# Transformer block and cross-attention network on one core: weights and set-up of the last loop made during the loop ahead of it

## The diff under test

The three blocks between the loops are gone. A new class, LastPrepared, owns the tiles of the last loop's constants, and the cross-attention, which was written out image by image before too, gets a background function on each engine that does one piece in an image: the loads at steps -1, 2 and 6, one column of the bias share on TensorE in each of steps 3 to 18, one piece of 256 columns of w1 or w2 in each of steps 19 to 42 (scale and high part on ScalarE, low part on GpSimd), the small set-up of the second network on VectorE in steps 4 to 31, its transposes at step 50, and the gram and quad matmuls in steps 54 to 59. The raw weights lie in the tile that the first three pairs of x take at step 60. The scaling of pieces is in place, on ScalarE; before, VectorE scaled and split whole weights. In the last loop the presets of GpSimd move into step 1, and on VectorE hidden_of and attended_of of the older pairs come ahead of normalise3. Of the diff, the long list of tiles and semaphores and the single passes of the second network's set-up, which are the same instructions as before, are left out.

```diff
-def prepare_projections(nc, parent, specs, scalars):
...
+class LastPrepared:
+
+
+
+
+    def __init__(self, nc, stack, work_stack):
+        sc = Scope(nc, stack, "last_")
+        ws = Scope(nc, work_stack, "lastw_")
+        self.R, self.RU = HB + 1, HB + 2
+        R, RU = self.R, self.RU
+        self.F = FF // P
...
+        self.x = sc.sb("x", [P, 6, 2, TT * D])
+        flat = self.x[:].rearrange("p n b d -> p (n b d)")
+        self.raw1 = flat[:, 0:KT * 2 * FF].rearrange("p (k n) -> p k n", k=KT)
+        self.raw2 = flat[:, KT * 2 * FF:KT * 2 * FF + self.F * D].rearrange("p (k n) -> p k n", k=self.F)
+        self.w1_hi, self.w1_lo = (sc.sb(n, [P, KT, 2 * FF], F16) for n in ("w1_hi", "w1_lo"))
+        self.w2_hi, self.w2_lo = (sc.sb(n, [P, self.F, D], F16) for n in ("w2_hi", "w2_lo"))
...
+    def chunks(self):
+
+
+        return [(1, k, c) for k in range(KT) for c in range(0, 2 * FF, D)] + [(2, f, 0) for f in range(self.F)]
+
+    def piece(self, chunk):
+        which, k, c = chunk
+        raw, hi, lo = ((self.raw1, self.w1_hi, self.w1_lo), (self.raw2, self.w2_hi, self.w2_lo))[which - 1]
+        return raw[:, k, c:c + D], hi[:, k, c:c + D], lo[:, k, c:c + D]
-def cross_attention(nc, pre, x1, context, x2):
+def cross_attention(nc, pre, last, w, ff, ff_norm, consts, x1, context, x2):
...
-            run_steps(eng, emit, ahead=3, behind=3, unroll=B)
+        def run(eng, emit, background=None):
+
+            for t in range(-3, B + 3):
+                if background:
+                    background(t)
+                emit(t, t)
...
+        SHARE, CHUNKS = 3, 3 + COLUMNS
+        TURN, FORMS = 50, 54
...
-                run(sp, emit)
+                def background(t):
+                    if t == -1:
+                        with nc.allow_non_contiguous_dma(reason="small vectors, once"):
+                            sp.dma_start(last.gain[:], per_partition(ff_norm["g"])).then_inc(q["raw_in"], 16)
+                            sp.dma_start(last.bias[:], per_partition(ff_norm["b"])).then_inc(q["raw_in"], 16)
+                            sp.dma_start(last.raw1, ff["w1"].rearrange("(k p) n -> p k n", p=P)).then_inc(q["raw_in"], 16)
+                    if t == 2:
+                        with nc.allow_non_contiguous_dma(reason="small vectors, once"):
+                            sp.dma_start(last.raw2, ff["w2"].rearrange("(k p) n -> p k n", p=P)).then_inc(q["raw_in"], 16)
+                            nw1, nb1, nw2, nb2 = last.norms
+                            loads = [(last.ident[:], consts["ident"]), (last.b1[:], per_partition(ff["b1"])),
+                                     (nw1[:], per_partition(w["norm1_w"])), (nb1[:], per_partition(w["norm1_b"])),
+                                     (nw2[:], per_partition(w["norm2_w"])), (nb2[:], per_partition(w["norm2_b"])),
+                                     (last.b1_wide[:], on_all(w["fc1_b"])),
+                                     (last.f5[0:HB], w["fc2_w"].rearrange("d r -> r d")), (last.f5[HB:R], w["fc2_b"].unsqueeze(0)),
+                                     (last.w3_wide[:], on_all(w["norm3_w"], R)),
+                                     (last.gam[:, 0], on_all(w["gamma1"], 64)), (last.gam[:, 1], on_all(w["gamma2"], 64))]
+                            loads += [(last.fc1[:, k, :], w["fc1_w"][:, k * P:(k + 1) * P].rearrange("r p -> p r")) for k in range(KT)]
+                            loads += [(last.w2_wide[:, i * D:(i + 1) * D], on_all(w["norm2_w"])) for i in range(TT)]
+                            loads += [(last.b2_wide[:, i * D:(i + 1) * D], on_all(ff["b2"])) for i in range(TT)]
+                            for tile, dram in loads:
+                                sp.dma_start(tile, dram).then_inc(q["consts_in"], 16)
+                            assert len(loads) == 12 + KT + 2 * TT
+                    if t == 6:
+                        sp.wait_ge(q["zero_out"], 1)
+                        sp.dma_start(last.g6[R:RU], w["norm3_b"].unsqueeze(0)).then_inc(q["late_in"], 16)
+                        sp.dma_start(last.b2_row[HB:R], w["norm2_b"].unsqueeze(0)).then_inc(q["late_in"], 16)
+                    if t == 58:
+
+                        sp.wait_ge(q["back_lo_out"], 1)
+                        sp.dma_start(last.back_all[8:8 + R], last.back_lo[0:R]).then_inc(q["back_placed"], 16)
+                        sp.dma_start(last.back_all[40:40 + RU], last.back_lo[32:32 + RU]).then_inc(q["back_placed"], 16)
+                    if t == 60:
+                        sp.wait_ge(q["lo_out"], len(chunks))
+                        for n in range(3):
+                            sp.dma_start(last.x[:, n], x2[2 * n:2 * n + 2].rearrange("b p n -> p b n")).then_inc(q[f"x_in{n}"], 16)
+
+                run(sp, emit, background)
+                sp.wait_ge(q["back_placed"], 32)
...
+                def background(t):
+                    if t == SHARE:
+                        pe.wait_ge(q["raw_in"], 16 * 4)
+                    if SHARE <= t < SHARE + COLUMNS:
+                        c = t - SHARE
+                        for k in range(KT):
+                            ins = nc.tensor.matmul(w1_share_ps[:, c:c + 1], last.raw1[:, k, c * P:(c + 1) * P], last.bias[:, k:k + 1],
+                                                   start=k == 0, stop=k == KT - 1)
+                        ins.then_inc(q["share_done"], 1)
+                    if t == TURN:
+                        pe.wait_ge(q["set1"], 4)
+                        for i, rows in enumerate((last.f5_c, last.g6)):
+                            for k in range(KT):
+                                ins = nc.tensor.transpose(turn_ps[:, i, k, :], rows[:, k * P:(k + 1) * P], ident[0:32, 0:32])
+                        ins.then_inc(q["turned"], 1)
+                    if FORMS <= t < FORMS + RU:
+                        a = t - FORMS
+                        if a == 0:
+                            pe.wait_ge(q["set4"], 1)
+                        for k in range(KT):
+                            ins = nc.tensor.matmul(gram_ps[:, a, :], last.gt_wide[:, k, a, :], last.gt[:, k, 0:RU], start=k == 0, stop=k == KT - 1)
+                        ins.then_inc(q["gram_done"], 1)
+                        if a < R:
+                            for k in range(KT):
+                                ins = nc.tensor.matmul(quad_ps[:, a, :], last.ft_wide[:, k, a, :], last.ft[:, k, 0:R], start=k == 0, stop=k == KT - 1)
+                            ins.then_inc(q["quad_done"], 1)
...
                 def sums(t, j, u):
                     if u == 0:
                         hold(pe, s["recip_out"], t)
+                        background(t)
                     pe.wait_ge(s["exp_out"], Q * t + u + 1)
...
+                def background(t):
+                    n = t - CHUNKS
+                    if n == 0:
+                        act.wait_ge(q["share_done"], COLUMNS)
+                        nc.scalar.activation(last.gain64[:], last.gain[:], ACT.Copy, scale=SW).then_inc(q["gain_out"], 1)
+                        act.wait_ge(q["gain_out"], 1)
+                    if 0 <= n < len(chunks):
+                        raw, hi, lo = last.piece(chunks[n])
+                        which, k, c = chunks[n]
+                        nc.scalar.activation(raw, raw, ACT.Copy, scale=last.gain64[:, k:k + 1] if which == 1 else SW).then_inc(q["scaled_out"], 1)
+                        act.wait_ge(q["scaled_out"], n + 1)
+                        nc.scalar.activation(hi, raw, ACT.Copy).then_inc(q["hi_out"], 1)
...
                     if prep:
                         high_z(t + 1, j + 1)
                         high_context(t + 1, j + 1)
+                    background(t)
                     if cur:
                         exp(t, j, 0)
                         exp(t, j, 1)
...
+                    if t == SHARE + COLUMNS:
+                        dve.wait_ge(q["share_done"], COLUMNS)
+                        dve.wait_ge(q["consts_in"], 16 * (12 + KT + 2 * TT))
+                        F = last.F
+                        nc.vector.tensor_tensor(last.bias_g[:], w1_share_ps[:, F:2 * F], last.b1[:, F:2 * F], ALU.add)
+                        nc.vector.tensor_tensor(last.b1[:, 0:F], w1_share_ps[:, 0:F], last.b1[:, 0:F], ALU.add).then_inc(q["bias_out"], 1)
+                        dve.wait_ge(q["bias_out"], 1)
+                        nc.vector.tensor_scalar(last.bias_a[:], last.b1[:, 0:F], SZ * SW, None, ALU.mult)
+                    if t == TURN:
+                        dve.wait_ge(q["turned"], 1)
+                        nc.vector.tensor_copy(last.ft[:], turn_ps[:, 0])
+                        nc.vector.tensor_copy(last.gt[:], turn_ps[:, 1]).then_inc(q["set3"], 1)
+                    if t == FORMS + RU:
+                        dve.wait_ge(q["gram_done"], RU)
+                        dve.wait_ge(q["quad_done"], R)
+                        nc.vector.tensor_scalar(last.gram[:], gram_ps, D ** -0.5, None, ALU.mult)
```

(172 more changed lines are left out.)

129 lines of the change are left out of this document (8 added, 121 removed).

## The computation

```python
# first network (x: 64 x 256 x 256, context: 64 x 77 x 256)
x = _attn(_ln(x, ln1), _ln(x, ln1), ...) + x           # 16 heads of 16, 8-bit q, k, v and weights
x = _attn(_ln(x, ln2), context, ...) + x               # the same, keys and values from the context
hg = _ln(x, ln3_g, ln3_b) @ ff_w1 + ff_b1              # 256 -> 2048
a, g = jnp.split(hg, 2, axis=-1)
x = a * gelu(g) @ ff_w2 + ff_b2 + x                    # 1024 -> 256
# second network, query_feature = x, input_features = context
norm_X, norm_F_L = ln(context, norm1), ln(x, norm2)
attended = attention(norm_F_L, norm_X, norm_X, scale)
h = gelu(attended @ fc1_w.T + fc1_b)                   # 256 -> 4
cross_attended = h @ fc2_w.T + fc2_b                   # 4 -> 256
norm_cross = ln(cross_attended, norm3)
self_attended = attention(norm_cross, norm_cross, norm_cross, scale)
out = norm_F_L + gamma2 * (cross_attended + gamma1 * self_attended)
```

## Baseline

| what | value |
|---|---|
| median of 3 runs | 3220.89 us |
| time of the profiled execution | 3225.61 us |
| its span | 3223.8 us |
| TensorE matmul busy | 3021.7 us, 94% |
| VectorE busy | 2418.9 us, 75% |
| ScalarE busy | 2027.1 us, 63% |
| GpSimd busy | 1537.5 us, 48% |
| mean granted clock of TensorE | 0.963 |

### One profiled run, no edit

How to read it: one execution, slowest core, us unless ns; L and a number is a source line. 1 busy time by engine, 2 the same in 40 slices (tenths; PEclk the granted TensorE clock), 3 DMA queues, 4 the chain that set the end, 5 groups by cost and what they waited for, 6 DMA issues and landing times. The chain is left out here.

```text
span 3223.8 us, 86267 instructions
## 1 busy us (share of the span) xinstructions
PE 3021.7 (94%) x32716; PEld 2155.4 (67%) x32716; DVE 2418.9 (75%) x4948; ACT 2027.1 (63%) x3700; POOL 1537.5 (48%) x1845
## 2 busy tenths in 40 slices
PE   7999999999999699999996499999999999999995
PEld 4666666666666488888885366666666666666664
DVE  5999999999998588888885466666666666666653
ACT  6888888888887366666663045555455555455553
POOL 6777777777776466666663022222222222222211
PEclk9999999999999799999998599999999999999996
DMA  2111111111110122221211200000000000000000
GB/s 84 36 40 35 35 35 35 35 35 35 36 40 18 40 62 62 62 61 60 60 60 42 79 18 25 31 31 31 31 31 31 31 31 31 30 26 25 16 16 27
DMA packets 91900, 124.99 MB, mean 39 GB/s; under 512 B 31938, under 2 KB 41826, under 8 KB 91106
## 3 DMA queue, kind: packets, MB, share of 16 engines
q1 hardware_dynamic: 91490, 119.49, 11.5%
HBM read 69.12 MB, written 50.33 MB: 37 GB/s over the span
## 5 line engine op out<-in xcount | busy, mean ns | idle before, releaser
L628 ACT ACTIVATE a_e<-a_scores_ps,pre_mul_score 128x1024 f32<-128x1024 f32 x512 | 574.9, 1123 | 142.8 <-PE a_scores_ps L431 142.7
L816 DVE TENSOR_TENSOR a_p<-a_e,a_spread_ps 128x1024 uint8<-128x1024 f32 x512 | 598.0, 1211 | 84.7 <-PE a_spread_ps L458 84.7
L894 POOL TENSOR_TENSOR a_folded<-a_e 128x512 f32<-128x512 f32 x384 | 480.4, 1272 | 77.9 <-DVE a_z L804 53.7
L1853 ACT ACTIVATE ff_gate<-ff_g_ps,ff_bias_g 128x512 f32<-128x512 f32 x256 | 175.6, 686 | 430.0 <-PE ff_g_ps L242 427.7
L1912 DVE SCALAR_TENSOR_TENSOR ff_u<-ff_a_ps,ff_bias_a,ff_gate 128x512 f32<-128x512 f32 x256 | 191.3, 747 | 333.7 <-PE ff_a_ps L242 238.9
L1193 ACT ACTIVATE a_e<-a_scores_ps,pre_mul_score 128x512 f32<-128x512 f32 x320 | 215.2, 693 | 165.8 <-PE a_scores_ps L1106 165.7
L242 PE MATMUL ff_out_ps<-ff_w_hi,ff_u_hi 128*128 128x256 f16 x1024 | 280.0, 273 | 0.0
L242 PE MATMUL ff_out_ps<-ff_w_hi,ff_u_lo 128*128 128x256 f16 x1024 | 279.9, 273 | 0.0
L242 PE MATMUL ff_out_ps<-ff_w_lo,ff_u_hi 128*128 128x256 f16 x1024 | 279.9, 273 | 0.0
L2154 POOL TENSOR_TENSOR ff_rstd<-ff_var_eps,l_half_power 128x4 f32<-128x4 f32 x32 | 32.3, 1009 | 442.6 <-DVE ff_var_eps L1898 442.6
L1309 DVE TENSOR_TENSOR a_p<-a_e,a_spread_ps 128x512 uint8<-128x512 f32 x320 | 214.1, 687 | 23.7 <-PE a_spread_ps L1127 23.5
(11 more groups left out here) (312 smaller groups left out, 8519.8 us busy)
## 6 DMA issues: line engine op xcount, KB each, us to landing
a_xs<-x_dram SPq DMA_DIRECT2D x64, 256.0 KB, 2.8
x<-a_y SPq DMA_DIRECT2D x64, 256.0 KB, 2.7
a_x_ring<-x SPq DMA_DIRECT2D x64, 256.0 KB, 2.6
x<-a_x_ring SPq DMA_DIRECT2D x64, 256.0 KB, 2.8
ff_x<-x SPq DMA_DIRECT2D x32, 512.0 KB, 3.7
out_dram<-ff_z_wide SPq DMA_DIRECT2D x32, 512.0 KB, 2.8
a_ctx<-ctx_turned_dram SPq DMA_DIRECT2D x64, 77.0 KB, 2.6
ff_ctx<-ctx_dram SPq DMA_DIRECT2D x32, 154.0 KB
```

The costliest lines, as they stand in the source:

```text
L628: nc.scalar.activation(e[:, j % 2, u], scores_ps, ACT.Exp, scale=score_mul[:, 0:1]).then_inc(s["exp_out"], 1)
L816: nc.vector.tensor_tensor(p_bytes[u], e[:, j % 2, u], spread_ps[u % 2][:].unsqueeze(2).to_broadcast([P, HU, TT, N]), ALU.mult).then_inc(s[ ...
L894: nc.gpsimd.tensor_tensor(folded[:, u], e[:, j % 2, u, :, 0], e[:, j % 2, u, :, 1], ALU.add).then_inc(s["fold_out"], 1)
L1853: nc.scalar.activation(gate[:, f % 2], g_ps[f % 2][:], ACT.Gelu, bias=bias_g[:, f:f + 1], scale=1.0 / (SZ * SW)).then_inc(s["gate_out"], 1)
```

## Expected

TensorE was taken to bound the kernel on both sides of the change, in the cross-attention and the last loop, mostly idling between. Sum: 3220.9 - 74.6 + 14 + 4 = 3164.3 us; predicted 3164 us, range 3151 to 3179.

## On the chip

Faster: a run takes 2.8% less time than it did.

The changed kernel takes 3132.87 us (median of 4 runs, 3129.38 to 3137.51) against 3221.43 us: a ratio of 0.9724, 95% interval 0.9707 to 0.9740. That is 88.6 us less, where 57 were forecast and the range ended at 3151 us. The profiled execution has a span of 3133.2 us against 3223.8, so 90.6 us are to be found in the two traces.

What follows compares the result with a forecast made beforehand.

Steps and rivals of the forecast that it cites:

- The direction: Whole kernel: faster by over 0.2% at 0.96, within 0.2% at 0.02, slower at 0.02.
- the largest term: Between cross-attention and last loop: statistics start where the set-up started, 1831.75 - 1757.13 = 74.6 us saved.
- two smaller terms: Cross-attention: 14 us of returned TensorE work plus 4 us together; last loop: new order zero, within 2 us.
- the first pairs of x have landed by then: End of the cross-attention: first pairs of x already loaded, so the statistics can start where the set-up started.
- the chain from the statistics to the first matmul: Ahead of the last loop: the chain to the feed-forward's first matmul stays.
- The step that failed first: Last loop: new order of attended factors taken as zero, within 2 us, as TensorE is full there.
- The later presets: Last loop: taken as zero, within 2 us, together with the new order of attended factors.
- The second step that failed: Cross-attention: 23.5 us of TensorE work at clock 0.58 returns as 12 to 17, say 14; 4 us more together.
- side effects: Cross-attention: large loads ahead of small, late first images behind 2 MB of weights, passes ahead of an exponential; 4 us together.
- The rival in which in-order engines hand every extra piece on as a stall of TensorE: Some 54 images: 1.5 us stall each, 81 us back against 74.6, about 3227 us; slower given 0.02.

## Afterwards

### Why the prediction was wrong in its size

The direction and the largest term were right, two smaller terms were not, and both errors went the same way.

The main cause of the 88.6 us is the empty stretch between the cross-attention and the last loop. The statistics of the first pair were forecast to come 74.6 us sooner after the end of the cross-attention, as only a meeting of the engines was left between them. From the last reciprocal of the cross-attention to the statistics it was 94.8 us before and is 19.0 after, so 75.7 us went. The cross-attention itself ended 8.4 us later, which leaves 67.3. With the old order kept in the last loop, moving the set-up alone gave 63 us (ratio 0.9804 to the kernel before), and with the new order in both kernels 68 us. That the first pairs of x have landed by then, and that the chain from the statistics to the first matmul keeps its length, was right too: no wait for a load stands there, and the chain takes 8.1 us in both.

The step that failed first is the one that took the new order of the attended factors (on VectorE hidden_of and attended_of of the older pairs ahead of normalise3) as zero, "as TensorE is full there". It is worth 21 to 26 us. The new order alone in the kernel before gave 3204.7 against 3225.7 us, and the changed kernel without it had a ratio of 0.9804 instead of 0.9724, 25.8 us more. Behind TensorE's busy share of 99% in the last loop stood a wait that the trace gives as 0.25 us in most steps, and without it a step was 0.41 us shorter (41.04 against 41.45): VectorE ran normalise3, 2.1 us of passes that themselves waited for GpSimd, ahead of the tiny products that TensorE's next transposes needed. In 26 steps that is 10.7 us, and the drain at the end took 5.6 us less, as the wait in it fell from 11.2 to 5.2 us. About 6 us more came from TensorE's clock: it fell to half for some 3.5 us in 6 of 26 steps before and in 1 after. The trace of the kernel before shows the waits for the attended factors, 16.7 us in the last loop and its drain; the prediction read the waits of the cross-attention only. The later presets were rightly taken as nothing: the stretch that holds them, from the first matmul to the first store, took 142.8 us instead of 143.3.

The second step that failed is the price in the cross-attention. It was forecast as 14 us of TensorE work and 4 us of side effects, and the cross-attention ended 8.4 us later. The error is in the larger part. The 16 columns of the bias share, 13.8 us at the low clock between the loops, were taken at their own length at the full clock because TensorE counted 245 of 250 us as busy. The images with them took 10.13 us as before. Each has 0.53 us of weight loads more, and they found room in the row of weight loads: two holes of 0.21 and 0.23 us at that place closed, and a wait for an exponential a little later fell from 0.37 to 0.27 us. With the products doubled the images took 10.57 us, so one set used up the room. What did cost were the five images with 8 small products (10.58 us in four of them, some 2.2 us in all, where the gram and quad matmuls had been 5.3 and 4.4 us at the low clock), a load that came 2.9 us late behind the constants, 1.8 us from the 24 weight pieces, and the set-up's copies; the side effects were some 6 us rather than 4.

The Trainium skill, "TensorE: Matmul & The Clock Gate", section "LDWEIGHTS (loading the stationary operand)", says that the time of a weight load goes with the columns of the weights and not with their rows, so that one of 32 rows takes as long as one of 128. The trace agrees for 77 and 128 rows: four loads of float16 weights with 128 columns took 0.24 and 0.23 us. The float32 loads of the share took 0.12 us each (8 in 0.97 us). Four more products with a single moving column made an image 0.44 us longer, as much as their weight loads (0.97 - 0.53 us), so their price is the load, and the place to look for room is the row of weight loads.

The rival in which in-order engines hand every extra piece on as a stall of TensorE was seen in small: 24 images with a weight piece cost 1.8 us in all, not 1.5 us each, and the whole cross-attention lost 8.4 us, not 81.

### What to carry to other kernels

Where an engine counts as nearly full by modelled busy time, ask for its waits in that very loop and look at the weight loads: a wait of 0.25 us in a step of 41.45 us, or room for 0.5 us of weight loads in an image of 10.13 us, is easily passed over in a busy share of 98 or 99%. When a change bundles a large move with a small reordering, price the reordering by the wait that it ends; here the waits fell by 11.5 us and the time by even more, 21 to 26. On an in-order engine, put the few tiny operations that TensorE waits for ahead of long passes that nobody is waiting for yet.

### What had not been expected of the hardware

TensorE's granted clock fell to half within a stretch where the trace has no idle time. One such dip in the kernel before, by its small matmuls and by the clock in stretches of 2 us:

```profile
2097.27 0.95 PE L1676 MATMUL ff_small_ps<-ff_nx_fc,ff_probs_t 77*128 77x4 f32 x8
2098.08 1.93 PE L1715 MATMUL ff_small_ps<-ff_u,ff_probs_t 128*128 128x8 f32 x16
```

```profile
2098.00:2100.00 2.00, 2.00 (x19) 1.00 0.00 0
2100.00:2102.00 2.00, 2.00 (x9) 0.68 0.00 0
2102.00:2104.00 2.00, 2.00 (x6) 0.50 0.81 242
```

Ahead of the fall from 2.4 to 1.2 GHz stand 2.6 us of 24 float32 matmuls with 4 or 8 moving columns. Every step has them, and most steps have no dip, but in all 24 dips of the 26 steps of these six kernels the fall comes 34 to 35.5 us behind the step's store, 0.4 to 1.3 us behind the last of these small matmuls. No run left them out, so it is not shown that they are the cause. The wait for the attended factors is not needed for a dip: with that wait gone and the step made 41.47 us long by two more large matmuls, 8 of 26 steps had a dip; at 41.04 us, with the same small matmuls, 1 of 26 had one in three kernels (the changed one, the kernel before with the new order alone, the changed one with the products of the bias share doubled). At 41.45 us it was 6 of 26 in the kernel before and 7 with the old order put back. So the number of dips goes with the length of the step, and two matmuls of 0.43 us cost 0.9 us a step in all (23.0 us in 26). This is shown for three lengths, 41.04, 41.45 and 41.47 us; why 41.04 is a good one was not tried.

The Trainium skill, "TensorE: Matmul & The Clock Gate", section "What's actually happening", says that the gate follows TensorE's recent activity on a schedule of its own that does not start with the kernel. That fits dips that come in every third to fifth step at one length and hardly at another; the schedule itself is not seen in these runs. The section "HAM oscillation — how this bites in real kernels" of the same page of the Trainium skill ties repeated falls to waits for DMA between bursts; here the falls came in steps with no recorded wait of TensorE at all, so such a wait is not what caused them.
